# A fused Mamba and mixture-of-experts layer: last chunk in halves, 71 expert tiles, tap sums in two instructions, new places

**Profile.** How to read it: one execution, slowest core, us unless ns; L and a number is a source line. 1 busy time by engine, 2 the same in 40 slices (tenths; PEclk the granted TensorE clock), 3 DMA queues, 4 the chain that set the end, 5 groups by cost and what they waited for, 6 DMA issues and landing times.

```text
span 1303.6 us, 20179 instructions
## 1 busy us (share of the span) xinstructions
PE 1088.3 (83%) x5428; PEld 814.2 (62%) x5428; DVE 1177.4 (90%) x2147; ACT 1012.3 (78%) x2155; POOL 1013.2 (78%) x660
## 2 busy tenths in 40 slices
PE   4478376488998989999999999999999999988756
PEld 2367365466666666676767667666767666665644
DVE  5774899799989899999999899999999899999795
ACT  2788344479878888889888888989888897977853
POOL 1386266668888987889898998889898998978664
PEclk8567686799999999999999999999999999999977
DMA  7457723544445454555545464555545455544435
GB/s 223 145 186 217 289 89 89 179 169 149 140 131 157 122 148 131 144 149 153 143 131 158 122 163 138 143 150 143 143 133 160 129 158 142 144 130 130 127 118 181
DMA packets 87309, 195.34 MB, mean 150 GB/s; under 512 B 11216, under 2 KB 47312, under 8 KB 87120
## 3 DMA queue, kind: packets, MB, share of 16 engines
q1 hardware_dynamic: 69008, 171.18, 40.0%
q0 software_dynamic: 17904, 22.82, 10.7%
q10 hardware_dynamic: 288, 0.07, 0.0%
HBM read 171.36 MB, written 26.61 MB: 152 GB/s over the span
## 4 chain that ended last, share of the span: by engine, by line
PE 31%; DVE 19%; POOL 17%; ACT 17%; issue 13%; DMA 2%; DVEq 1%; POOLq 0%; ACTq 0%
POOL part L761 12%; DVE hb L1117 8%; ACT aexp L550 6%; PE yps L855 6%; DVE bps L1096 6%; PE bankX L1009 4%; PE bankH L975 4%; PE bankV L999 3%; PE bankG L880 2%; POOL acc L816 2%; ACT tap L610 2%; PE bankV L880 2%; PE bankG L890 1%; ACT L550 1%; PE bankX L940 1%
## 5 line engine op out<-in xcount | busy, mean ns | idle before, releaser
L761 POOL TENSOR_TENSOR part<-hb,bcr 128x1024 f32<-128x1024 f32 x256 | 631.1, 2472 | 150.4 <-DVE hb L1117 92.6
L1117 DVE TENSOR_TENSOR_SCAN hb<-aexp,carry,bps 128x256 f32<-128x256 f32 x768 | 546.6, 735 | 7.0 <-ACT aexp L550 5.8
L550 ACT ACTIVATE aexp<-delta,Am 128x256 f32<-128x256 f32 x1024 | 446.5, 505 | 59.9 <-DVE hb L1117 58.4
L855 PE MATMUL yps<-idn,part 128*128 128x128 f32 x2048 | 303.8, 288 | 102.7 <-POOL part L761 102.3
L855 PEld LDWEIGHTS yps<-idn,part 128*128 128x128 f32 x2048 | 252.6, 149 | 178.4 <-POOL part L761 114.4
L1096 DVE TENSOR_TENSOR bps<-ups,bcr 128x512 f32<-128x512 f32 x512 | 346.1, 676 | 1.8 <-DMA bcr<-brows 0.7
L1117 DVE TENSOR_TENSOR_SCAN hb<-aexp,bps 128x256 f32<-128x256 f32 x256 | 168.2, 675 | 24.5 <-ACT aexp L550 22.1
L1009 PE MATMUL bankX<-w,scr 128*128 x576 | 139.1, 385 | 11.2 <-ACT scr L701 9.2
L975 PE MATMUL bankH<-w,scr 128*128 x288 | 137.5, 600 | 2.6 <-issue 2.3
L999 PE MATMUL bankV<-v,scr 128*128 x288 | 135.7, 593 | 1.9 <-DVE y L1252 1.0
L816 POOL DMA_INDIRECT acc<-scr,idx x72 | 115.9, 1610 | 19.9 <-issue 10.6
(11 more groups left out here) (178 smaller groups left out, 1702.0 us busy)
## 6 DMA issues: line engine op xcount, KB each, us to landing
bcr<-brows SPq DMA_DIRECT2D x256, 512.0 KB
w<-in_W SPq DMA_DIRECT2D x2, 4096.0 KB, 22.0
xch<-in_x SPq DMA_DIRECT2D x16, 256.0 KB, 3.8
w<-in_x SPq DMA_DIRECT2D x4, 1024.0 KB, 9.7
xt<-scr SPq DMA_DIRECT2D x16, 256.0 KB, 2.6
acc<-scr SPq DMA_DIRECT2D x16, 256.0 KB, 2.8
v<-in_V SPq DMA_DIRECT2D x1, 4096.0 KB, 16.4
acc<-mst POOLq DMA_DIRECT2D x15, 256.0 KB
```

Source lines behind the costliest of these rows:

```text
L550: nc.scalar.activation(aexp[:, w % EXP_SLOTS, i, :], delta[:, c % 2, e, :], ACT.Exp, scale=Am[:, e, n:n + 1]).then_inc(s_a, 1)
L761: nc.gpsimd.tensor_tensor(part[:, slot:slot + 2, :, :], hb[:, state:state + 2, :, :], bcr[:, row:row + 2, CH:2 * CH].unsqueeze(2).to_broad ...
L855: mm = pe.matmul(yps[:, s, i * P:(i + 1) * P], part[:, w % (2 * PART_PAIRS), i, s * P:(s + 1) * P], idn[:, :], start=(n == 0 and s == 0 an ...
L1117: v.tensor_tensor_scan(hb[:, w % STATE_SLOTS, i, :], aexp[:, w % EXP_SLOTS, i, :], bps[w % 2][:, i, :], first, ALU.mult, ALU.add).then_inc ...
```

**Starting point.**

| what | value |
|---|---|
| time, median of 3 runs | 1302.2 us (1301.74 to 1307.64) |
| the profiled execution's own time | 1305.43 us |
| its span | 1303.6 us |
| VectorE busy | 1177.4 us (90%) |
| TensorE busy | 1088.3 us (83%) |
| GpSimd busy | 1013.2 us (78%) |
| ScalarE busy | 1012.3 us (78%) |
| VectorE busy from 320 to 480 us | 149.1 of 160 us |
| VectorE busy from 800 to 960 us | 154.7 of 160 us |
| VectorE busy from 1250 to 1304 us | 37.9 of 54 us |
| DMA queue of SyncE and ScalarE | 171.18 MB, 40.0% of 16 engines' span |

**Computes.**

```python
xn = layernorm(x)
x = x + mamba(xn) + ffn(xn)

# mamba: E = 512 channels, N = 16 states, 4 taps
rn = rmsnorm(xn) * norm_w
skip, x_in = rn @ skip_w.T, rn @ in_w.T
conv = conv_b + sum(xp[:, k:k + L, :] * conv_w[:, k] for k in range(4))
x = silu(conv)
delta = softplus(x @ wd1.T @ wd2.T + wd2_b)
h = exp(delta * A) * h + (delta * x) * B      # a scan over the 1024 tokens, for each of 16 states
y = sum_n(h * C) + x * W_D
mamba = xn + (y * silu(skip)) @ out_w.T

# ffn: 8 experts, the 2 with the smallest gates for each token
gates = softmax(xf @ Wr)
ffn = sum_k score_k * ((silu(xf @ W1[e_k]) * (xf @ V1[e_k])) @ W2[e_k])
```

**Modification.** The last chunk's gating and projection are cut into halves of the channels. Pieces T1, T2 and T3 stand behind units 22, 28 and 25 of the last chunk, T4 and T5 in the epilogue. The number of expert tiles is 71; chunk 9 has five in place of six. ScalarE writes all four tap products into one tile, and GpSimd adds them with one instruction of 128x512 and one of 128x256. The tables of places and LATER have new numbers.

```diff
-JT = TOKENS * TOPK // P + EXPERTS
+JT = TOKENS * TOPK // P + EXPERTS - 1
...
 B_PLACES = {
-    0: [0, 2, 5, 6, 6, 7, 8, 12, 12, 14, 14, 15, 17, 21, 22, 25, 28, 29],
-    1: [3, 4, 6, 6, 6, 7, 11, 11, 12, 16, 16, 16, 21, 24, 24, 24, 24, 24],
-    14: [4, 4, 6, 7, 7, 8, 11, 15, 15, 19, 19, 23, 23, 27, 27, 28, 28, 28],
-    "other": [4, 6, 7, 7, 12, 12, 12, 14, 14, 16, 16, 18, 21, 24, 24, 24, 27, 27],
+    0: [1, 3, 5, 5, 7, 7, 8, 9, 9, 11, 11, 13, 17, 22, 22, 25, 28, 30],
+    1: [3, 4, 6, 6, 7, 8, 8, 8, 12, 18, 18, 18, 20, 23, 23, 26, 26, 26],
+    14: [4, 4, 5, 5, 7, 11, 13, 16, 16, 18, 18, 22, 23, 26, 27, 27, 28, 28],
+    "other": [4, 6, 7, 7, 12, 12, 12, 14, 14, 16, 16, 18, 21, 24, 24, 25, 27, 27],
 }
-FFN_TILES = {c: {2: 4, 3: 5, 4: 5, 5: 5, 14: 5}.get(c, 6) for c in range(2, 15)}
+FFN_TILES = {c: {2: 4, 3: 5, 4: 5, 5: 5, 9: 5, 14: 5}.get(c, 6) for c in range(2, 15)}
 O_PLACES = {
-    1: [0, 0, 5, 10, 10],
-    14: [3, 3, 4, 15, 16],
-    15: [2, 3, 7, 10, 20],
+    1: [0, 3, 5, 9, 11],
+    14: [3, 3, 4, 14, 19],
+    15: [2, 3, 11, 13, 15],
     "other": [3, 3, 4, 15, 19],
 }
 F_PLACES = {
-    0: [0, 2, 3, 8, 12, 13, 16, 19, 19, 23, 24, 25, 25, 25, 25, 25, 27, 29],
-    1: [2, 5, 6, 9, 12, 16, 22, 25, 28, 29],
-    2: [0, 5, 6, 9, 10, 17, 17, 27, 29, 30, 30, 31],
-    "five": [0, 6, 7, 11, 11, 15, 17, 17, 18, 19, 22, 29, 29, 30, 31],
-    "six": [0, 0, 5, 7, 8, 9, 10, 15, 15, 17, 17, 19, 26, 26, 28, 29, 29, 31],
-    15: [6, 21, 28, 28, 28],
+    0: [1, 3, 5, 10, 11, 13, 15, 17, 19, 23, 25, 26, 26, 26, 26, 26, 27, 29],
+    1: [2, 4, 6, 8, 12, 18, 21, 23, 27, 28],
+    2: [0, 7, 8, 10, 10, 16, 16, 26, 28, 30, 31, 31],
+    "five": [0, 6, 8, 10, 13, 15, 17, 17, 18, 19, 20, 29, 29, 30, 31],
+    "six": [0, 0, 5, 8, 8, 11, 11, 15, 15, 17, 17, 19, 26, 27, 28, 29, 29, 31],
+    15: [17, 23, 27, 29, 29],
 }
-LAST_GATE = (25, 27)
+LAST_GATE = (16, 24)
+LAST_HALVES = (22, 25, 28)
...
 LATER = {
-    "PE": {"M": 3, "B5": 4},
-    "ACT": {"B4": 1, "SP": 1, "O2": 1, "B3": 2, "X2": 1, "B5": 2, "D": 6, "B2": 1},
-    "DVE": {"FA": 1, "FB": 1, "X2": 4, "O1": 1, "O2": 5, "DL": 6},
-    "POOL": {"FC": 2, "O3": 6, "CW": 1, "CV": 2, "D": 6, "O2": 2, "DL": 2, "RES": 3, "O1": 6, "U": 1},
-    "SP": {"B3": 3, "R": 2, "B1": 2, "D": 3, "MF": 2, "FC": 5, "FA": 6, "B5": 3},
+    "PE": {"M": 4, "B5": 1, "B2": 1},
+    "ACT": {"B4": 1, "SP": 1, "O2": 1, "B3": 2, "X2": 1, "D": 6, "B2": 1},
+    "DVE": {"FA": 1, "FB": 1, "X2": 4, "O1": 1, "O2": 6, "DL": 4},
+    "POOL": {"FC": 2, "O3": 6, "CW": 1, "CV": 1, "D": 4, "O2": 3, "DL": 1, "RES": 1, "O1": 3, "U": 5, "FB": 1, "MF": 1, "R": 1},
+    "SP": {"B3": 3, "R": 2, "B1": 2, "MF": 3, "FC": 6, "FA": 4, "B5": 2},
 }
...
     last = CHUNKS - 1
-    return [("O1", 0, last), ("O3", 0, last), ("O3", 1, last)]
+    return [("T4", 0, last), ("T5", 0, last)]
...
# ScalarE, a tap piece (CV)
-                    if e == 0 and c >= 2:
-                        wait_x2_read(act, c)
                     at_least(act, brow_w, 32 * c)
-                    nc.scalar.activation(x2[:, c % 2, e, :], xin[:, e, 0:CH], ACT.Identity, bias=cb[:, e:e + 1], scale=cw[:, e, 0:1])
+                    nc.scalar.activation(tap[:, 0, :], xin[:, e, 0:CH], ACT.Identity, bias=cb[:, e:e + 1], scale=cw[:, e, 0:1])
                     for w in range(1, TAPS):
-                        ins = nc.scalar.activation(tap[:, w - 1, :], xin[:, e, w:w + CH], ACT.Copy, scale=cw[:, e, w:w + 1])
+                        ins = nc.scalar.activation(tap[:, w, :], xin[:, e, w:w + CH], ACT.Copy, scale=cw[:, e, w:w + 1])
...
# GpSimd, its sum (CW)
-                    nc.gpsimd.tensor_tensor(x2[:, c % 2, e, :], x2[:, c % 2, e, :], tap[:, 0, :], ALU.add).then_inc(cvs, 1)
-                    nc.gpsimd.tensor_tensor(tap[:, 1, :], tap[:, 1, :], tap[:, 2, :], ALU.add).then_inc(cvs, 1)
-                    pool.wait_ge(cvs, 2 * k + 2)
-                    nc.gpsimd.tensor_tensor(x2[:, c % 2, e, :], x2[:, c % 2, e, :], tap[:, 1, :], ALU.add).then_inc(conv, 1)
+                    if e == 0 and c >= 2:
+                        wait_x2_read(pool, c)
+                    nc.gpsimd.tensor_tensor(tap[:, 0:2, :], tap[:, 0:2, :], tap[:, 2:4, :], ALU.add).then_inc(cvs, 1)
+                    pool.wait_ge(cvs, k + 1)
+                    nc.gpsimd.tensor_tensor(x2[:, c % 2, e, :], tap[:, 0, :], tap[:, 1, :], ALU.add).then_inc(conv, 1)
...
# TensorE
+                elif kind == "T1":
+                    c = piece[2]
+                    wait_free(pe, "H", piece)
+                    diagonal("H", 0, c)
+                    pe.wait_ge(y_taken, 2 * c + 1)
+                    turned("H", 0).then_inc(full["H"], 1)
+                elif kind == "T2":
+                    c = piece[2]
+                    wait_free(pe, "V", piece)
+                    diagonal("V", 1, c)
+                elif kind == "T3":
+                    c = piece[2]
+                    wait_taken(pe, "H", ("T1", 0, c))
+                    for s, b in enumerate("HG"):
+                        wait_free(pe, b, piece)
+                        for k in range(2):
+                            pe.matmul(bank[b][:, 0:D], y1[:, k, s * P:(s + 1) * P], outw[:, k, :], start=(k == 0), stop=False,
+                                      skip_group_check=True)
+                elif kind == "T4":
+                    c = piece[2]
+                    pe.wait_ge(y_taken, 2 * c + 2)
+                    turned("V", 1).then_inc(full["V"], 1)
+                elif kind == "T5":
+                    c = piece[2]
+                    wait_taken(pe, "V", ("T2", 0, c))
+                    for s, b in enumerate("HG"):
+                        for k in range(2, KE):
+                            mm = pe.matmul(bank[b][:, 0:D], y1[:, k, s * P:(s + 1) * P], outw[:, k, :], start=False, stop=(k == KE - 1),
+                                           skip_group_check=True)
+                        mm.then_inc(full[b], 1)
...
# VectorE
-                elif kind == "O3" and piece[2] == CHUNKS - 1:
-                    s = piece[1]
-                    wait_full(dve, "HV"[s], piece)
-                    dve.wait_ge(ld_last, 16)
-                    wait_landed(dve, ("O3", 1, CHUNKS - 2))
-                    v.tensor_tensor(mst[:, s, :], bank["HV"[s]][:, 0:D], last[:, s, :], ALU.add).then_inc(free["HV"[s]], 1)
+                elif kind == "T1" or kind == "T4":
+                    q, b, c = ((0, "H"), (1, "V"))[kind == "T4"] + piece[2:]
+                    wait_full(dve, "V", ("O3", 1, c - 1))
+                    wait_taken(dve, "GV"[q], ("O2", q, c))
+                    wait_full(dve, b, piece if q == 0 else ("T2", 0, c))
+                    v.tensor_tensor(y1[:, 2 * q:2 * q + 2, :], bank[b][:, :].rearrange("p (k t) -> p k t", k=2), y1[:, 2 * q:2 * q + 2, :],
+                                    ALU.mult).then_inc(free[b], 1)
+                elif kind == "T5":
+                    c = piece[2]
+                    for s, b in enumerate("HG"):
+                        wait_full(dve, b, ("T3", 0, c))
+                        dve.wait_ge(ld_last, 16)
+                        wait_landed(dve, ("O3", 1, CHUNKS - 2))
+                        v.tensor_tensor(mst[:, s, :], bank[b][:, 0:D], last[:, s, :], ALU.add).then_inc(free[b], 1)
```

More of the change, by code:

```diff
@@ L117, in pieces @@
             at[place].append(("O2", q, c))
+        for kind, place in zip(("T1", "T3", "T2"), LAST_HALVES):
+            at[place].append((kind, 0, c))
     if c == 0:
@@ L187, in banks_of @@
     return {"B1": ["G"], "B3": ["G"], "O1": ["H", "V"],
+            "T1": ["H"], "T2": ["V"], "T3": ["H", "G"],
             "RP": ["H", "V"], "MF": ["X"]}.get(kind, [])
@@ L273, in mamba_moe @@
         dg = sb("dg", [P, KE, P])
-        tap = sb("tap", [P, TAPS - 1, CH])
+        tap = sb("tap", [P, TAPS, CH])
         y1 = sb("y1", [P, KE, CH])
@@ L456, in do @@
                         load_rows(1)
[L457 to L461, removed]
+                elif kind == "T5":
+                    c = piece[2]
+                    for s, b in enumerate("HG"):
+                        t = SUB * c + s
+                        wait_taken(sp, b, ("T3", 0, c))
                         sp.dma_start(out_rows[t * P:(t + 1) * P, :], mst[:, s, :]).then_inc(o_out, 16)
@@ L858, in sum_parts, with diagonal, turned @@
                 mm.then_inc(s_sum, 1)
+            def diagonal(b, q, c):
+                for i in range(2):
+                    pe.matmul(bank[b][:, i * CH:(i + 1) * CH], dg[:, 2 * q + i, :], x2[:, c % 2, 2 * q + i, :],
+                              start=(i == 0), stop=False, skip_group_check=True)
+            def turned(b, q):
+                for s in range(SUB):
+                    for i in range(2):
+                        e = 2 * q + i
+                        mm = pe.matmul(bank[b][:, i * CH + s * P:i * CH + (s + 1) * P], yT[:, s, e * P:(e + 1) * P], idn[:, :],
```

(4 more changed lines are left out.)

**Effect.** Faster: a run takes 1.6% less time than it did.

| | before | after |
|---|---|---|
| median, us | 1303.01 (4 runs, 1301.74 to 1307.64) | 1283.55 (4 runs, 1281.5 to 1285.48) |
| ratio, 95% interval | | 0.9837 [0.9817, 0.9857] |
| the profiled execution's own time, us | 1305.43 | 1284.09 |
| its span, us | 1303.6 | 1282.3 |

The change takes 19.5 us off the median, 18.6 to 23.8 us by the interval of the ratio. The head of the page of the kernel after: busy us, share of the span and instructions of each engine.

What follows compares the result with a forecast made beforehand. The prediction took VectorE to pace the chunk loop and a serial chain to bound the end. Terms of 5 us (end), 2 (tile) and 4 (tap sums) made 11 us less, 1291 us, 80% range 1283 to 1299.

Steps and rivals of the forecast that it cites:

- The moved places may add or take a few microseconds.: The new places of pieces in the chunks: a few microseconds either way, with no term in the sum.
- The end: Serial chain behind the last scan: 5.8 us less by gating and projecting half inside the loop, 0.7 back, net 5.
- half a projection of the first tile (about 1.0): Part of the serial end left behind the last sum: half of the first tile's projection, taken at about 1.0 us.
- The copy and the load that slide later: At the end, the last tile's scatter delays the big copy and last rows' load about 3.7 us, just missing costing.
- The tile: One expert tile fewer: two VectorE operations of 0.67 us plus their waits, 2 us.
- The tap sums: GpSimd additions, three become two: 0.4 us each of 56, some 23; 4 us back from VectorE's 29.9 us wait.
- The other side: New places make TensorE late, VectorE's waits grow a third per chunk, 10 to 15 us: 1308 us; chance of slower 0.06.

**Why the prediction missed the size of the gain.**

The forecast was 11 us less, 1291 us, from 1302.2; measured were 1283.55 us, 19.5 less by the medians and 21 by the ratio. The direction held. The time came out at the low edge of the range of 1283 to 1299 us; by the ratio, 0.9837 of 1302.2 us, it would be 1281.0, just below it.

**The step that failed: "The moved places may add or take a few microseconds."** The prediction gave the new places no term of the sum and no reason for that; all its rows lie behind 320 us. The new places of the first two chunks are the main cause of the result: with the tables of these chunks alone put back the kernel took 1295.18 us, 11.6 more, and the old kernel with the new places of all chunks but the last, and nothing else, took 1295.80 us, 7.7 less than before. Their gain is made in the first 250 us, where VectorE does tap steps and the slot mapping that no later chunk has: chunk 0 fell from 109.6 to 105.3 us, chunk 1 from 103.4 to 97.1. Two mechanisms carry chunk 1 in the tests, and each was run by itself:

- A VectorE instruction on SBUF tiles that begins while GpSimd multiplies states out of SBUF waits for the end of that product. Three of the old pieces stood behind odd units, whose scan also starts the product; there single steps took 2.45 and 2.47 us, against 0.485 alone, and each ended 0.29 us behind the product. Moving just those three to even places shortened chunk 1 by 2.4 us, with no gain of the whole kernel clear of the noise, and by 3.2 us with the mapping early; moving the new kernel's tap pieces to odd places lengthened chunk 1 by 8.8 us and the kernel by 7.9. The Trainium skill, page "SBUF — State Buffer", section "Who interferes with whom", states that a VectorE instruction with two SBUF inputs contends with a GpSimd instruction that reads SBUF, and calls the ports that the two engines share an exclusive lock. By that rule the collisions were to be expected from the places alone, and the traces agree.
- Chunk 2 cannot open before ScalarE has copied the first gathered rows, as that copy stands ahead in ScalarE's list, and the gather cannot begin before the last mapping piece is summed. With the last mapping pieces and the gather one and two units earlier chunk 1 fell by 5.6 us, from 106.2 to 100.6.

The second test says less of the change than its 5.6 us. Its starting point, the old tables under the new table of later shifts, issues the gather 4.6 us behind the indices, where the kernel before issued it 0.3 us behind them, and its chunk 1 takes 106.2 us, where that of the kernel before took 103.4. Between the two kernels of the change themselves, VectorE's busy time in chunk 1 fell by 3.0 us: the tap steps and one add of `delta` lost 5.3 us of waiting inside themselves, and the cast that writes the slot indices, which now begins inside a product, took up 1.8; smaller ones make up the rest. Its idle time fell by 3.4 us, of which 3.2 is a wait for TensorE's sum of the mapping; what VectorE loses to the gather did not fall (4.3 us before, 3.7 and 0.9 after).

Chunk 0's part, 4.3 us, was seen but not taken apart: VectorE's waits for ScalarE's exponentials there are 18.4 us after and 21.6 before, and those for its fills of `ups` 2.2 and 4.2. VectorE's busy time there is the same, 77.9 us, so all of it is waiting. Which of the moved pieces does it stays open.

**The end, forecast at 5 us net: mis-sized.** With the old end put back the kernel took 1284.87 us, 1.3 more, which is inside the noise, and the last chunk with the end 3.0 us more in the trace. The mechanism was right: the chain behind the last sum is 4.4 us shorter, where 5.8 were forecast. The term that failed is "half a projection of the first tile (about 1.0)": it took 2.07 us, as long as the whole one before (1.96). The granted clock was 0.50, TensorE's level of 1.2 GHz, over the whole of the last 14 us, where the old end had 0.75. The first half of the same projection, run in the loop at a granted clock of 1.00, took 1.03 us, so the level of the clock is the whole of this term's error. In the old end TensorE worked nearly without a break from its products of x with W_D on; in the new one it stands idle for 0.7 to 1.2 us between its groups of matmuls. The Trainium skill, page "TensorE: Matmul & The Clock Gate", section "What's actually happening", says that the clock is set by how busy the array has been recently; the granted clock in the two stretches fits that, and no run here isolates what kept it low. The loop also took back 1.7 us and not 0.7.

**The copy and the load that slide later: right.** Against the last sum the load of the last rows was issued 3.7 us later, as forecast. It landed 13.7 us behind its issue where it had been 15.4, near 1275.9 us, two microseconds ahead of the first add at 1278.01, and cost nothing.

**The tile, 2 us: right.** Put back alone it took 2.2 us by the medians, 3.5 in its chunk.

**The tap sums, 4 us: near in size, wrong on the wait.** The addition of 512 elements takes 1.40 us where 1.3 was estimated, so 0.31 us for each of 56 and 18 us of GpSimd in all, not 23. Still, the kernel with three additions took 1289.13 us, 5.6 more: 5.0 us of VectorE's idle time in chunks 2 to 14 is what they gave. The prediction took it from VectorE's wait for the tanh of the expert pieces, by way of TensorE; that wait is 26.0 us with the old sums and 26.2 with the new. What fell are the waits for ScalarE's exponentials (12.1 to 10.4 us), for its fills of `ups` (3.7 to 2.5) and 2.2 us of idle time ahead of scans. By which path GpSimd's sums reach ScalarE stays open. Between the forecast and the runs the two traces alone had been read to say 0 to 2 us, since the six-tile chunks had not become shorter; that was wrong, as chunks 2 to 14 differ by up to 3.7 us between traces of the same code. Whether the new places of these chunks cost something stays open too.

**The other side** was that the new places would make TensorE late in each chunk. VectorE's wait for the tanh of the expert pieces went from 29.8 to 26.2 us; it did not grow. In chunks 2 to 14 the wait for the exponentials did, from 4.4 to 10.4 us, but all idle time of VectorE there fell, from 50.4 to 46.7.

By medians the parts come to 11.6 (first tables), 5.6 (tap sums), 2.2 (tile) and 1.3 (end), together 20.7 us against 19.5 measured. Each has an interval of some 4 us to either side, and the first starts from a chunk 1 that is 2.8 us longer than in the kernel before, so the near agreement is partly luck. The smaller two rest on the chunk lengths of the traces. The three terms that the prediction had, forecast at 11 us, come to 9.1; what lifts the result above the forecast is the places.

**What to carry to other kernels.**

A table of places is a change like any other: cut both traces at the starts of the repeating stages before giving "only moved" pieces a small number, and read the unlike stages at the start, not just the steady loop. Compare the same operation's minimum, median and maximum duration at different places; a spread of five to one on one shape is a wait that no list of waits shows, and here another place (the parity of the unit) took most of it away at no cost. When a variant puts back half of a change, check that its starting point is as long as the old kernel there. Halved work on a serial end is to be priced at the clock granted there: here half a projection took as long as the whole one had.

**What the runs showed of the hardware that was not expected.**

- VectorE's three-operand step of 128x256 took 0.485 us alone and 2.45 to 2.47 us when it began 0.2 to 0.4 us into a GpSimd product of 2.4 to 2.6 us; a cast of 128x71 from SBUF to SBUF took 2.01 us when it began 0.39 us into a product of 2.34 us, and 0.20 otherwise. The scans, with one operand in PSUM, ran beside the same products at their usual 0.73 us.
- On GpSimd an addition of 128x512 took 1.40 us and those of 128x256 between 0.73 and 0.86, so one instruction in place of two saved 0.3 us.
- Four matmul passes with 256 columns took 2.07 us at a granted clock of 0.50 and 1.03 us at 1.00 in the same kernel; eight passes took 1.96 us in the old end, where the clock had risen.
- TensorE could begin on the rows of the first gather 8.7 us after its issue (237.91 to 246.57 us); a load of 4 MB was issued on another queue 0.05 us behind the gather. In the kernel before it was 8.4 us, and 6.4 us with the old tables put back, where the load was issued 4.6 us ahead of the gather. No run isolates the load.
